# Stacks of q and k turned by DMA transposes in place of TensorE transposes

### What does this kernel compute?

```python
xn = _layernorm(x)                                   # 32 x 256 x 128
q, k, v = (split(xn @ W.T + b) for W, b in ((Wq, bq), (Wk, bk), (Wv, bv)))   # 16 heads of 8
q, k = (_apply_rope(_rmsnorm(t, norm_w), cos, sin) for t in (q, k))
scores = einsum('bqhd,bkhd->bhqk', q, k)
pattern = square(scores / D_HEAD) * causal
attn = xn + einsum('bhqk,bkhd->bqhd', pattern, v).reshape(B, S, D_MODEL) @ Wo.T
g = softmax(layer_norm(xn, rn_g, rn_b) @ router_w.T)   # top 2 of 4, renormalized
hid = relu(layer_norm(einsum('bsd,edh->bseh', xn, w1), ln_g, ln_b))
out = x + attn + layer_norm(sum(top2_w * take(einsum('bseh,ehd->bsed', hid, w2), top2_idx)), on_g, on_b)
```

### Which lines change?

The 16 TensorE transposes and the two ACT copies of a batch are taken out. The SyncE queue, which already loads x and stores y, issues two DMA transposes per batch, one for each tile of 128 rows (128 x 1,024 fp16, 256 KB), from `stack` to `qk_t` in SBUF. They start when the stack is whole and batch n - 2 has read its `qk_t`; the scores wait for their completion, and the next writer of the single `stack` waits for it too. `transpose_std` now waits for the variances, which free `ps_a`. The orders of work on DVE, ACT, POOL and PE are changed as well: on PE, `expert_out(h, 2)` and `expert_out(h, 3)` move back, `gram(n, 1)`, `hidden` and `weigh_values` are interleaved anew; on DVE, the stack's writers stay together ahead of the roots; on ACT, `squares`, `high_half` and `relu` change places; on POOL, two products move. The part of DVE's order around the stack is shown.

```diff
         s_stack = signal("s_stack", 2)
-        s_stack_ps = signal("s_stack_ps", 2)
-        s_qk_t = signal("s_qk_t", 2)
+        stack_turned = [signal(f"stack_turned{p}", NT * 16 // 2) for p in range(2)]
...
 
+            def turn_stacks(n, p):
+                sp.wait_ge(s_stack.sem, s_stack.at(n, 2))
+                if s_scores.due(n - 2, NG):
+                    sp.wait_ge(s_scores.sem, s_scores.at(n - 2, NG))
+                sp.nop(nofuse=True)
+                for t in range(NT):
+                    sp.dma_start(qk_t[p][:, :, t * 128:(t + 1) * 128],
+                                 stack[:, t].rearrange("p k h s d -> p (k h s d)"),
+                                 transpose=True).then_inc(stack_turned[p].sem, 16)
+
             def batch(j, p):
                 n, q = j + 1, 1 - p
                 if exists(n) and exists(n + 2):
                     if s_base0.due(n, 1):
                         sp.wait_ge(s_base0.sem, s_base0.at(n, 1))
                     sp.dma_start(x_in[q][:], x_v[:, bass.ds((n + 2) * NT, NT), :]).then_inc(x_loaded[q].sem, 16)
+                if exists(n):
+                    turn_stacks(n, q)
...
+                if has_n:
+                    variances(n, q, 1)
+                    stack_low(n)
+                if has_m:
+                    input_moments(m, p)
+                if has_j:
+                    router_weights(j, p, 4)
+                if has_n:
+                    stack_k(n)
+                    stack_q(n)
+                    router_var(n, q, 1)
+                if has_h:
                     output_moments(h, q)
                 root2_input(m, q, has_n, has_m, has_h)
-                if has_n:
-                    stack_low(n)
-                    stack_k(n)
+                if has_j:
+                    combine(j, p, 0, 0)
+                    combine(j, p, 0, 1)
+                if has_n:
+                    mean_squares(n, 0)
...
-            def high_half(n):
+            def high_half(n, p):
                 act.wait_ge(s_rope_qk.sem, s_rope_qk.at(n, 1))
-                if s_stack_ps.due(n - 1, 2):
-                    act.wait_ge(s_stack_ps.sem, s_stack_ps.at(n - 1, 2))
+                o = 1 - p
+                if stack_turned[o].due(n - 1 - o, NT * 16):
+                    act.wait_ge(stack_turned[o].sem, stack_turned[o].at(n - 1 - o, NT * 16))
                 a.activation(stack[:].rearrange("p t k h s d -> p (t k h) s d")[:, :, 0, :],
                              rope_qk[:].rearrange("p (h d) -> p h d", d=DH), ACT.Copy).then_inc(s_high.sem, 1)
-
-            def take_stacks(n, p, k):
-
-                act.wait_ge(s_stack_ps.sem, s_stack_ps.at(n, k + 1))
-                if k == 0 and s_scores.due(n - 2, NG):
-                    act.wait_ge(s_scores.sem, s_scores.at(n - 2, NG))
-                a.activation(qk_t[p][:, k * NG:(k + 1) * NG, :].rearrange("p g s -> p (g s)"),
-                             ps_a[:].bitcast(F16), ACT.Copy).then_inc(s_qk_t.sem, 1)
...
                 if has_j:
-                    take_stacks(j, p, 1)
                     gates(j)
...
-                if has_n:
-                    take_stacks(n, q, 0)
...
-            def transpose_stacks(n, k):
-                if k == 0:
-                    pe.wait_ge(s_stack.sem, s_stack.at(n, 2))
-                    pe.wait_ge(s_var.sem, s_var.at(n, NV))
-                else:
-                    pe.wait_ge(s_qk_t.sem, s_qk_t.at(n, 1))
-                dst = ps_a[:].bitcast(F16)
-                for g in range(NG):
-                    for t in range(NT):
-                        at = g * SEQ + t * 128
-                        rows = stack[:, t, k, g * NC:(g + 1) * NC].rearrange("p h s d -> p (h s d)")
-                        last = t_.transpose(dst[:, at:at + 128], rows, ident16[:])
-                last.then_inc(s_stack_ps.sem, 1)
-
             def transpose_std(n):
                 pe.wait_ge(s_std_cols.sem, s_std_cols.at(n, 3))
-                pe.wait_ge(s_qk_t.sem, s_qk_t.at(n, 2))
+                pe.wait_ge(s_var.sem, s_var.at(n, NV))
                 pe.wait_ge(s_r2_wide.sem, s_r2_wide.at(n, 1))
                 for t in range(NT):
                     t_.transpose(ps_a[0:96, t * 128:(t + 1) * 128], std_cols[:, t, :], ident)
@@ -1273,7 +1262,7 @@
 
 
                 if g == 0:
-                    pe.wait_ge(s_qk_t.sem, s_qk_t.at(j, 2))
+                    pe.wait_ge(stack_turned[p].sem, stack_turned[p].at(j - p, NT * 16))
...
                 has_h, has_j, has_n, has_m = exists(h), exists(j), exists(n), exists(m)
-                if has_h:
-                    expert_out(h, q, 2)
                 if has_n:
                     transpose_x(n, q)
                 if has_j:
                     transpose_std(j)
                     scores(j, p, 0)
                 if has_h:
-                    expert_out(h, q, 3)
+                    expert_out(h, q, 2)
                 if has_n:
                     project(n, q, 0)
                     project(n, q, 1)
@@ -1366,27 +1353,23 @@
                     setup_gram()
                 if has_n:
                     gram(n, q, 0)
+                if has_h:
+                    expert_out(h, q, 3)
                 if has_j:
                     hidden(j, p, 0)
+                if has_n:
+                    gram(n, q, 1)
+                if has_j:
                     weigh_values(j, p, 0)
+                    hidden(j, p, 1)
                     scores(j, p, 2)
-                if has_n:
-                    gram(n, q, 1)
-                if has_j:
-                    hidden(j, p, 1)
                     expert_out(j, p, 0)
+                    hidden(j, p, 2)
+                    weigh_values(j, p, 1)
                     scores(j, p, 3)
-                    weigh_values(j, p, 1)
-                    hidden(j, p, 2)
+                    expert_out(j, p, 1)
+                    hidden(j, p, 3)
                     weigh_values(j, p, 2)
-                if has_n:
-                    transpose_stacks(n, 0)
-                if has_j:
-                    hidden(j, p, 3)
-                    expert_out(j, p, 1)
-                if has_n:
-                    transpose_stacks(n, 1)
-                if has_j:
                     weigh_values(j, p, 3)
```

More of the change, by code:

```diff
@@ L796, in batch @@
                 if has_j:
+                    router_logits(j, 2)
+                    std_columns(j, 1)
+                if has_m:
+                    input_stats(m, p)
+                if has_j:
+                    gate_total(j)
+                if has_n:
+                    xt_low(n, q)
+                if has_j:
                     router_rank(j, 1)
+                if has_h:
+                    scale_z(h, q)
+                if has_j:
                     router_rank(j, 2)
-                    std_columns(j, 1)
-                    router_logits(j, 2)
-                if has_n:
-                    router_var(n, q, 1)
+                    router_rank(j, 3)
                 if has_h:
@@ L805, in batch @@
                     combine(h, q, 2, 1)
-                    scale_z(h, q)
-                if has_j:
-                    router_rank(j, 3)
                 if has_n:
-                    xt_low(n, q)
-                if has_m:
-                    input_stats(m, p)
-                if has_n:
-                    x_twice_low(n, q)
                     rope_cos(n, 0)
@@ L818, in batch @@
                     router_weights(j, p, 0)
-                if has_m:
-                    input_moments(m, p)
+                    router_weights(j, p, 1)
+                if has_n:
+                    x_twice_low(n, q)
                 if has_j:
-                    gate_total(j)
+                    router_weights(j, p, 2)
+                if known(j) and j == -1:
+                    setup_gram()
+                if has_n:
+                    variances(n, q, 0)
                 if has_h:
@@ L826, in batch @@
                     add_attention(h, q)
-                if has_j:
-                    router_weights(j, p, 1)
-                if known(j) and j == -1:
-                    setup_gram()
-                if has_n:
-                    variances(n, q, 0)
-                if has_j:
-                    router_weights(j, p, 2)
                 if has_n:
                     rope_sum(n)
-                    variances(n, q, 1)
                 if has_j:
@@ L841, in batch @@
                     output_stats(h, q)
-                    output_moments(h, q)
-                root2_input(m, q, has_n, has_m, has_h)
                 if has_n:
+                    variances(n, q, 1)
                     stack_low(n)
-                    stack_k(n)
-                newton2(m, 0)
+                if has_m:
+                    input_moments(m, p)
                 if has_j:
@@ L850, in batch @@
                 if has_n:
+                    stack_k(n)
                     stack_q(n)
-                newton2(m, 1)
-                if has_n:
```

(77 more changed lines are left out.)

### What did one profiled run look like?

The page is one execution under the profiler, slowest core; times in us unless marked ns, Lnnn a source line. Parts: engine busy times, 40 slices in busy tenths (PEclk is TensorE's granted clock), DMA queues, the critical chain, the costliest instruction groups (busy, mean ns, idle before and its releaser), DMA issues.

```text
span 594.4 us, 20346 instructions
## 1 busy us (share of the span) xinstructions
PE 563.4 (95%) x6350; PEld 453.1 (76%) x6350; DVE 509.8 (86%) x2467; ACT 461.3 (78%) x878; POOL 292.3 (49%) x427
## 2 busy tenths in 40 slices
PE   5629999999999999999999999999999999999994
PEld 2517888887887888878878888788788888887873
DVE  5587889989898889898888998989888989889863
ACT  0338888888888888888888888888888888888871
POOL 2115455455655554456555544565555445655541
PEclk9958999999999999999999999999999999999998
DMA  3100000000000000000000000000000000000000
GB/s 101 36 0 12 10 20 12 19 19 20 9 18 18 18 9 18 18 18 9 18 18 18 9 18 18 18 9 18 18 18 9 18 18 18 9 18 9 11 10 19
DMA packets 20775, 10.34 MB, mean 17 GB/s; under 512 B 1911, under 2 KB 20749, under 8 KB 20750
## 3 DMA queue, kind: packets, MB, share of 16 engines
q1 hardware_dynamic: 20750, 10.03, 6.0%
HBM read 5.83 MB, written 4.19 MB: 17 GB/s over the span
## 4 chain that ended last, share of the span: by engine, by line
PE 92%; DVE 3%; issue 2%; DMA 1%; ACT 1%; POOL 0%; SPq 0%; POOLq 0%; DVEq 0%; ACTq 0%
PE ps_o L1330 21%; PE ps_z L1300 17%; PE ps_h L1209 8%; PE ps_h L1211 6%; PE ps_h L1210 6%; PE ps_a L1259 5%; PE ps_h L1317 5%; PE ps_s L1281 5%; PE ps_a L1245 5%; PE ps_a L1246 3%; PE ps_o L1339 2%; PE ps_a L1267 2%; PE ps_a L1269 1%; PE ps_h L1224 1%; PE ps_s L1284 1%
## 5 line engine op out<-in xcount | busy, mean ns | idle before, releaser
L1066 POOL TENSOR_SCALAR_AFFINE_SELECT probs<-probs 128x512 f32<-128x512 f32 x256 | 178.9, 710 | 206.3 <-ACT probs L977 204.3
L977 ACT ACTIVATE probs<-ps_s 128x768 f32<-128x768 f32 x256 | 197.0, 810 | 22.0 <-PE ps_z L1300 16.7
L1330 PE MATMUL ps_o<-w_sb,hid_t 128*128 128x128 f32 x1024 | 141.2, 281 | 0.9 <-DVE acc L757 0.8
L1330 PEld LDWEIGHTS ps_o<-w_sb,hid_t 128*128 128x128 f32 x1024 | 124.6, 191 | 12.4 <-issue 10.1
L1300 PE MATMUL ps_z<-probs,vz 128*32 128x256 f32 (+1 forms) x2048 | 109.8, 332 | 0.0
L984 ACT ACTIVATE hid_t<-ps_h 128x512 f32<-128x512 f32 x128 | 76.0, 594 | 10.0 <-PE ps_h L1317 7.8
L1300 PEld LDWEIGHTS ps_z<-probs,vz 128*32 128x32 f32 x2048 | 53.4, 109 | 39.0 <-issue 4.9
L1209 PE MATMUL ps_h<-xt_h,w_h 128*128 128x256 f32 x256 | 78.8, 308 | 0.0
L638 DVE CUSTOM_DVE_ANT_0 scrap<-ps_a,x_low 128x128 f32<-128x128 f32 x256 | 58.8, 286 | 22.0 <-PE ps_a L1246 21.1
L757 DVE SCALAR_TENSOR_TENSOR acc<-ps_o,scale_e,acc 128x128 f32<-128x128 f32 x192 | 58.6, 347 | 16.6 <-PE ps_o L1330 14.3
L1317 PE MATMUL ps_h<-std_t,b_rows 128*128 128x256 f32 x256 | 72.0, 281 | 0.0
(11 more groups left out here) (172 smaller groups left out, 1156.4 us busy)
## 6 DMA issues: line engine op xcount, KB each, us to landing
x_in<-in_L_attn_x SPq DMA_DIRECT2D x32, 128.0 KB, 2.1
out<-y SPq DMA_DIRECT2D x32, 128.0 KB, 1.8
w_raw<-in_L_ffn_w SPq DMA_DIRECT2D x1, 512.0 KB, 4.1
w_sb<-in_L_ffn_w SPq DMA_DIRECT2D x1, 512.0 KB, 3.8
b_raw<-in_L_ffn_ln_b SPq DMA_DIRECT2D x12, 1.0 KB
consts<-in_constants SPq DMA_DIRECT2D x1, 136.0 KB, 2.9
consts<-in_constants SPq DMA_DIRECT2D x1, 90.0 KB, 2.4
w_raw<-in_L_attn_Wq SPq DMA_DIRECT2D x1, 64.0 KB
```

The source lines that it names most:

```text
L977: a.activation(probs[g % 2][:, heads, :], ps_s[:, heads, 0:3 * 128], ACT.Square, scale=1.0 / DH).then_inc(s_probs.sem, 1)
L1066: g_.affine_select(out=diagonal, in_=diagonal, compare_op=ALU.is_ge, fill=0.0, base=0, pattern=[[0, 2], [0, 2], [1, 128]], channel_multipl ...
L1330: last = t_.matmul(ps_o[:, t * D:(t + 1) * D], hid_t[e % 2][:, at:at + 128], w2_sb[:, e * CH + c, :], start=(c == 0), stop=(c == CH - 1))
```

### How fast was the old version?

| | before |
|---|---|
| time, median of 3 | 596.8 us (596.77 to 599.46) |
| the profiled execution's own time | 596.33 us |
| its span in the trace | 594.4 us |
| mean granted TensorE clock | 0.983 of full |
| PE busy (matmul) | 563.4 us, 95% |
| PE weight loads busy | 453.1 us, 76% |
| DVE busy | 509.8 us, 86% |
| ACT busy | 461.3 us, 78% |
| POOL busy | 292.3 us, 49% |
| DMA moved | 10.34 MB, mean 17 GB/s |
| chain that ended last | PE 92%, DVE 3%, issue 2%, DMA 1%, ACT 1% |
| of it, the stack transposes (L1259) | 5% |
| L1259, 512 transposes | 40.2 us busy, 223 ns each |
| L952, 64 ACT copies of 128x1024 | 65.2 us busy, 1018 ns each |

### What was predicted before the run?

The prediction took TensorE, busy 95% of the span, as the bound: removing 0.97 us per batch saves 31 us, giving 566 us; some 10 us given back through VectorE makes 576 us, with a range of 560 to 643 us.

### Faster or slower?

The kernel now needs 2.9% less time.

The kernel after takes 580.14 us (median of 4, 579.63 to 581.45) beside 596.84 us for the kernel before on the same chip: a ratio of 0.971, 95% interval 0.968 to 0.974. The profiled execution's span fell from 594.4 to 577.9 us.

The account below looks back on a forecast made before the run.

Parts of the forecast that it names:

- The transposes hold TensorE for 0.97 us of a batch: Two groups of stack transposes on TensorE, 0.43 + 0.54 us per batch, no wait hidden behind; removal worth 31 us over 32 batches.
- A third of that, 10 us, is given back by VectorE: VectorE, nearly as full, holds TensorE back in places once batches shorten; about 10 us of the gain is lost, giving 576 us.
- Also because four orders are changed at once: Changed orders of work, named as a further reason that VectorE would hold TensorE back; no size of its own.
- The copy is there in time: Transposed stack copy before the scores: about 5.8 us window; a plain 512 KB load landed in 4.1 us; called the weakest step.
- The rival in which the transposes take twice as long (643 us): DMA transposes take 8.2 us against 5.8; TensorE waits 2.4 us before each batch's scores, adding 77 us; slower overall given 0.38.

### Why was the prediction right in its direction and short on what is given back?

**The main cause.** The time fell because 16 transposes per batch left TensorE, the engine that set the pace, and because the orders changed with them. With the transposes and their copies put back into the new orders, the kernel took 608.65 us instead of 580.14. With the DMA transposes in the old orders it took 592.87. The gain that is missing went to VectorE, which GpSimd's masks hold up: with the later masks narrowed (a kernel that leaves the rest of them out), and nothing changed on TensorE or VectorE, the kernel took 564.71 us, with TensorE busy without a gap.

**The transposes hold TensorE for 0.97 us of a batch, so their removal is worth 31 us and would give 566 us: right in kind, and in its size partly luck.** The kernel with narrowed masks, in which TensorE's busy time has no gap, ended at 564.7 us, 15.86 us a batch, against 16.95 us before: 1.09 us. This is the sum of two steps, of which the prediction priced a part of one. The new orders with the transposes still in them make a batch 0.26 us longer (17.21 us). From there to the kernel with narrowed masks it is 1.35 us shorter: 0.97 us are the transposes themselves, 0.13 us a wait for the copies that went with them, and about 0.22 us lie in the value and expert products, for a reason that was not isolated.

**A third of that, 10 us, is given back by VectorE: the right engine, a term that was mis-sized.** It was 15.4 us, by the kernel with narrowed masks. The kernel ended at 580.1 instead of 576 us for that reason. TensorE waited for the columns of the standard deviations 15 times in 400 us, 9.5 us in all, and the place of this wait is the only one at which its timeline is longer than with narrowed masks (0.81 beside 0.29 us of a batch).

**What holds VectorE back is not only that it is full.** The prediction had counted its work and its waits, and not what GpSimd does to it. A root input of 128x18 takes 0.18 us when it starts with or ahead of a mask on GpSimd, and 0.63 us when the mask is 0.04 us ahead: it ends when the mask ends. With masks of 0.31 us the same instruction took 0.31 us, and with them VectorE's busy time per batch fell from 14.85 to 14.06 us. Of that fall, the two normalizations of x in a batch make 0.30 us, the two logits 0.23 and the root input 0.16.

The Trainium skill, "SBUF — State Buffer", section "Who interferes with whom", says that VectorE and GpSimd share one pair of SBUF ports as an exclusive lock, and that the one that issues first holds it for the whole instruction; a VectorE instruction with two SBUF inputs, or in a mode that uses two ports, can be kept waiting so. The trace agrees: 0.18 us level with the mask, 0.63 us behind it.

**"Also because four orders are changed at once": the wrong way round.** The new orders were taken as a risk. With the DMA transposes in the old orders the kernel took 592.9 us; the new orders with the DMA take another 12.7 us off. Without the DMA they lose 10.7 us. The two parts are worth little or less than nothing alone, since in the old orders a loop that runs through VectorE needs 16.81 us of a batch, just under the 16.95 us that TensorE needed. The prediction had seen that VectorE stood 0.63 us in front of the second gram product, a matmul from which it takes variances; it did not see that the order around that wait would set the pace as soon as TensorE was lighter. Moving that product alone, or it and one call of ScalarE, into their new places made the kernel slower, 607.3 and 603.2 us: TensorE then waited for VectorE to have read the first gram product out of the same buffer, 6.1 and 6.3 us in 400. Which moves do the work stays open.

**The copy is there in time: right.** From the end of the stack's last writer to the scores there were 6.5 us (303.78 to 310.27), where 5.8 had been forecast. The last copy landed about 4.5 us after the first issue, where 4.1 had been taken from a plain transfer of the same bytes. The rival in which the transposes take twice as long (643 us) did not come; with twice as many of them the scores did wait for the DMA, and the kernel took 604.95 us.

The Trainium skill, "Advanced Engine Details and Errata", section "X-Bar Transpose (TRN2)", says that transposing DMAs are as fast as regular ones. In landing time the trace agrees: 3.2 us for 256 KB, between 2.1 us for 128 KB and 4.2 us for 512 KB of plain loads. The time that an issue holds the queue differs: 1.3 us for a transpose, 0.39 us for a plain transfer of 128 KB.

### What carries over to other kernels?

Taking work off the fullest engine is worth that work only down to the next loop. Work out the length of that loop, with its waits, in the old order: where it stands within a per cent of the old period, as here (16.81 against 16.95 us), the removal and a new order belong together, and each alone can look useless. For a DMA that is moved onto the path, work out the margin at its reader from issue time and landing time of the last issue; here 1.8 us were left, and doubling the issues used them up.

When an engine on the path comes late and its listed waits do not explain it, compare the spread of the durations of one small instruction. A minimum of 177 ns and a median of 633 ns is a wait in disguise, which no list of waits shows.

### What did the runs show of the hardware that was not expected?

- A VectorE instruction on 18 values per partition takes 0.18 or 0.63 us, by whether GpSimd's 128x512 mask started before it. From 212 us on the order of the two starts, about 0.04 us, went with whether a batch took 15.82 or 16.65 us.
- A DMA transpose of 128 x 1,024 fp16 within SBUF holds SyncE's queue for 1.3 us, three times a plain issue, and lands 3.2 us after its issue. Four in a row held the queue for 5.35 us, and the last landed 3.3 us after its own issue.
- The same TensorE instructions took 17.21 us of a batch in one order and 16.95 us in another, and in both TensorE was busy without a gap. About half of the difference stands at a weight load that waited for a copy on ScalarE, so a busy share of 100% can hide a wait.
